# MoE token lists: six of the eight one-hots of places per token tile on ScalarE, the rest on VectorE

## The edit

ScalarE gets a program of its own in this block. For each token tile it writes |place - iota| into the buffers of the choices 0 to 5 (six activations of 128x128), waits until they are written, and turns them with one activation over all six (128x768) into max(0, 1 - distance), which is one where the place is equal and zero elsewhere. VectorE makes the one-hots of places of choices 6 and 7 only, and all eight of the tile numbers as before. ScalarE waits with t for the matmuls of t - 2, as VectorE does, and TensorE waits for both. The matmuls and the buffers stay as they are.

```diff
--- before.py
+++ after.py
@@ -1790,6 +1790,7 @@
 RW = 8
 RY = 4
 RC = 8
+ACT_K = 6
 
 
 def moe_stage(core, w, x_rows, y_rows, slot_row, coef8):
@@ -1966,11 +1967,30 @@
                     pe.matmul(ps[:, 4, 256:256 + NE], ones_b[0:NE, :], ahead[:, :], start=True, stop=True)\
                       .then_inc(sem("bases_ready"), 1)
                     for t in range(NT):
+                        pe.wait_ge(sem("places_ready"), t + 1)
                         pe.wait_ge(sem("hot_ready"), t + 1)
                         for k in range(TOPE):
                             last = pe.matmul(ps[:, 5, 0:NTILE], hot_place[:, t % 2, k, :], hot_tile[:, t % 2, k, :],
                                              start=(t == 0 and k == 0), stop=(t == NT - 1 and k == TOPE - 1))
                         last.then_inc(sem("placed"), 1)
+
+                @block.scalar
+                def _(act):
+
+                    def distances(t):
+                        if t >= 2:
+                            act.wait_ge(sem("placed"), t - 1)
+                        for k in range(ACT_K):
+                            last = act.activation(hot_place[:, t % 2, k, :], iota[:, 0:P], ACT.Abs, scale=-1.0,
+                                                  bias=place[:, t, k:k + 1])
+                        last.then_inc(sem("distances_ready"), 1)
+
+                    act.wait_ge(sem("place_found"), 1)
+                    for t in range(NT):
+                        distances(t)
+                        act.wait_ge(sem("distances_ready"), t + 1)
+                        hot = hot_place[:, t % 2, 0:ACT_K, :]
+                        act.activation(hot, hot, ACT.Relu, scale=-1.0, bias=1.0).then_inc(sem("places_ready"), 1)
 
                 @block.vector
                 def _(dve):
@@ -2003,14 +2023,15 @@
                     chain(dve.tensor_copy(slot_row[:, :, :], slot[:, :, :]))
                     dve.tensor_scalar(place_u[:, :, :], slot_row[:, :, :], P - 1, None, ALU.bitwise_and)
                     chain(dve.tensor_scalar(tile_u[:, :, :], slot_row[:, :, :], 7, None, ALU.logical_shift_right))
-                    dve.tensor_copy(place[:, :, :], place_u[:, :, :])
+                    dve.tensor_copy(place[:, :, :], place_u[:, :, :]).then_inc(sem("place_found"), 1)
                     chain(dve.tensor_copy(tile_f[:, :, :], tile_u[:, :, :]))
                     for t in range(NT):
                         if t >= 2:
                             dve.wait_ge(sem("placed"), t - 1)
                         for k in range(TOPE):
-                            dve.tensor_scalar(hot_place[:, t % 2, k, :], iota[:, 0:P], place[:, t, k:k + 1], None,
-                                              ALU.is_equal)
+                            if k >= ACT_K:
+                                dve.tensor_scalar(hot_place[:, t % 2, k, :], iota[:, 0:P], place[:, t, k:k + 1], None,
+                                                  ALU.is_equal)
                             last = dve.tensor_scalar(hot_tile[:, t % 2, k, :], iota[:, :], tile_f[:, t, k:k + 1],
                                                      token[:, t:t + 1], ALU.is_equal, ALU.mult)
                         last.then_inc(sem("hot_ready"), 1)
```

## The program it belongs to

```python
def _L0_ffn_ref(hidden_states, router_w, e_bias, Wg, Wu, Wd, SWg, SWu, SWd):
    x = hidden_states.reshape(-1, orig_shape[-1])
    topk_idx, topk_w = _route(x, router_w, e_bias)      # 8 of 64 experts per token
    coef = jnp.zeros((T, E)).at[jnp.arange(T)[:, None], topk_idx].add(topk_w)
    g = jnp.einsum('th,ehi->tei', x, Wg)
    u = jnp.einsum('th,ehi->tei', x, Wu)
    h = jax.nn.silu(g) * u * coef[:, :, None]
    moe_out = jnp.einsum('tei,eih->th', h, Wd)
    shared = jax.nn.silu(x @ SWg) * (x @ SWu) @ SWd
    return (moe_out + shared).reshape(orig_shape)
```

## Where the time went without the edit

| what | value |
|---|---|
| time, median of 3 | 3170.84 us (3167.89 to 3186.72) |
| the profiled execution: time, span | 3162.55 us, 3160.8 us |
| granted TensorE clock, mean of the span | 0.902 of full speed |
| busy share of the span: PE, DVE, ACT, POOL | 79%, 56%, 30%, 37% |
| matmuls of the table (L1971) | 256 records for 128 matmuls, from 1057.2 us to 1119.3 us |
| one-hots of places (L2012), of tiles (L2014) | 128 each, median duration 370 and 465 ns, from 1053.1 us to 1116.4 us |
| VectorE's waits in that loop for the matmuls of t - 2 | 0.9 us, once |
| ScalarE in that loop | no instruction; 109.16 us idle until 1128.81 us |
| granted clock in 1053 to 1057, 1057 to 1085, 1085 to 1116 us | 0.50, 0.93, 1.00 |

### Profiler output for the unedited kernel

One profiled execution on the slowest core, in us unless ns is written; L12 is line 12 of the kernel. 1 busy time (PEld: TensorE's weight loads), 2 busy tenths in 40 slices (PEclk: granted clock), 3 DMA queues, 4 the chain that ended last, 5 costly groups with the idle time before them and its releaser, 6 DMA issues. The chain is left out here.

```text
span 3160.8 us, 55073 instructions
## 1 busy us (share of the span) xinstructions
PE 2485.8 (79%) x21854; PEld 1931.3 (61%) x21854; DVE 1777.3 (56%) x4141; ACT 942.3 (30%) x1781; POOL 1163.8 (37%) x827
## 2 busy tenths in 40 slices
PE   4889898858873588887478889289983978969797
PEld 2566676645662567787435556256661877968696
DVE  2668777734434833342246775222327796978854
ACT  2664746313331022221145555122211202111010
POOL 0678788930000044443252330000000553544453
PEclk9999999979895899999779999689986989989898
DMA  2010101020001079999831110501100000000000
GB/s 96 21 41 14 54 1 54 1 71 21 21 1 41 1 238 315 307 327 255 245 93 35 46 41 2 217 20 42 42 1 1 2 2 2 2 2 2 2 2 28
DMA packets 100588, 213.96 MB, mean 68 GB/s; under 512 B 14708, under 2 KB 55928, under 8 KB 97912
## 3 DMA queue, kind: packets, MB, share of 16 engines
q1 hardware_dynamic: 78776, 151.95, 13.8%
q0 software_dynamic: 16528, 53.17, 5.9%
q10 hardware_dynamic: 5040, 5.47, 0.5%
HBM read 181.01 MB, written 29.53 MB: 67 GB/s over the span
## 5 line engine op out<-in xcount | busy, mean ns | idle before, releaser
L2495 POOL TENSOR_TENSOR pr_hot_w<-pr_hot_tile,pr_w_parts 128x512 bf16<-128x512 bf16 x192 | 324.4, 1715 | 257.7 <-DVE pr_hot_tile L2578 257.7
L550 DVE TENSOR_TENSOR_SCAN ssm_h<-ssm_dA,ps 128x1024 f32<-128x1024 f32 x128 | 290.9, 2280 | 142.7 <-PE ps L256 119.9
L525 POOL TENSOR_TENSOR ssm_h<-ssm_h,ssm_c_all 128x1024 f32<-128x1024 f32 x128 | 310.5, 2426 | 149.5 <-DVE ssm_h L550 149.2
L2041 POOL DMA_INDIRECT moe_xg<-x_rows_scratch,moe_token_row x192 | 187.6, 977 | 325.0 <-PE ps L2057 186.6
L256 PEld LDWEIGHTS ps<-ssm_diag_b,ssm_uT 128*128 128x128 f32 x2048 | 253.6, 196 | 58.4 <-issue 45.1
L2366 PE MATMUL ps<-pr_xT_old,pr_down 128*128 128x128 f32 x2048 | 251.4, 284 | 26.2 <-issue 16.6
L2366 PEld LDWEIGHTS ps<-pr_xT_old,pr_down 128*128 128x128 f32 x2048 | 244.6, 199 | 33.9 <-issue 33.0
L256 PE MATMUL ps<-ssm_diag_b,ssm_uT 128*128 128x128 f32 x2048 | 256.5, 280 | 9.7 <-DVE ssm_h L550 9.7
L2073 PE MATMUL ps<-moe_xgT,moe_weights 128*128 128x128 f32 x1536 | 199.5, 285 | 59.6 <-DMA moe_weights<-L_ffn_experts_dram 53.0
L2393 PE MATMUL ps<-pr_up,pr_act_h 128*128 128x256 f32 x1024 | 232.4, 389 | 9.4 <-DVE pr_act_h L2593 9.4
L2073 PEld LDWEIGHTS ps<-moe_xgT,moe_weights 128*128 128x128 f32 x1536 | 186.7, 199 | 70.9 <-issue 38.8
(11 more groups left out here) (335 smaller groups left out, 4453.5 us busy)
## 6 DMA issues: line engine op xcount, KB each, us to landing
moe_weights<-L_ffn_experts_dram SPq DMA_DIRECT2D x192, 384.0 KB, 6.0
y_rows_scratch<-moe_y SPq DMA_DIRECT2D x96, 256.0 KB, 6.5
ssm_c_all<-xdbl_scratch SPq DMA_DIRECT2D x16, 1024.0 KB, 4.7
ga_cT<-ctx_T_dram SPq DMA_DIRECT2D x4, 1601.0 KB, 6.5
ca_cT<-ctx_T_dram SPq DMA_DIRECT2D x4, 1601.0 KB
ca_cN<-ctx_dram SPq DMA_DIRECT2D x4, 1536.0 KB
sa_flipped<-rel_rows_scratch SPq DMA_DIRECT2D x1, 4096.0 KB, 17.2
pr_down<-L_ffn_down_T_dram POOLq DMA_DIRECT2D x1, 4096.0 KB, 19.4
```

The source lines that it names most:

```text
L525: pool.tensor_tensor(hs, hs, c_all[:, HS * part:HS * (part + 1), :], ALU.mult)\
L550: dve.tensor_tensor_scan(h[:, s % RING, :, :].rearrange("p s t -> p (s t)"), dA[:, s % RING, :, :].rearrange("p s t -> p (s t)"), ps[:, HS ...
L2041: pool.indirect_dma_start(xg[:, i % RX, :], None, x_rows[:, :], bass.IndirectOffsetOnAxis(ap=token_row[:, i:i + 1], axis=0))\
L2495: last = pool.tensor_tensor(hot_w[:, r % 2, part, :, :], hot_tile[:, r % 2, :, :], w_parts[:, part, q, c * CG:(c + 1) * CG].unsqueeze(2) . ...
```

## Forecast, written ahead of the run

VectorE was taken to bound the 66.2 us table loop; 2.9 + 15 x 2.93 + 2.87 = 49.7 us saves 16.5, less 2 for the half clock, so 14.5 us: 3156 us, range 3144 to 3172.

## On the chip

Run time stayed within half a per cent, down by 0.44%.

The kernel after takes 3154.12 us, median of nine (3149.09 to 3165.77); the kernel before, run beside it nine times, 3170.84 us (3159.09 to 3186.72). The ratio is 0.9956, with a 95% interval from 0.9940 to 0.9972: faster by 0.44%, some 9 to 19 us of 3170.84.

The account below looks back on a forecast made before the run.

Parts of the forecast that it names:

- Step 1: In the table-building loop, VectorE sets the pace at about 3.95 us per token tile; each one-hot costs it 0.21 us.
- Step 2: In the loop, ScalarE's six 128x128 activations take 1.85 us and one of 128x768 0.84 us: 2.7 us per tile.
- Step 3: In the loop, two buffer sets couple the engines: two tiles cost 2.9 + 2.87 + 0.1 us, one 2.93.
- Step 4: At the loop's start, TensorE at half clock is no longer hidden behind VectorE: 2 us of the saving given back.
- Step 5: Rival in the loop: two table loads of 1.28 us per tile, time 3192 us; slower by over 1% given 0.03.
- Step 6: Behind the loop, engines meet and the gather waits for the table, so the 14.5 us saving reaches the end.

## Afterwards

### Why the prediction was right

**The main cause.** The loop that builds the table of tokens went from 66.2 to 51.7 us, 14.5 us less, since VectorE, which had set its pace alone with 3.89 us per token tile, lost six one-hots of 0.2 us each. Of these 1.2 us per tile 1.0 was realised, as the new pace is 2.91 us. In the kernel before, two tiles in a row started 3.89 us apart, and TensorE waited for VectorE ahead of each:

```profile
1085.34 2.87 PE L1971 MATMUL ps<-dp_hot_tile,dp_hot_place 128*128 128x192 f32 x16 [1.02 <-DVE dp_hot_tile L2014]
...
1089.23 2.06 PE L1971 MATMUL ps<-dp_hot_tile,dp_hot_place 128*128 128x192 f32 x11 [1.02 <-DVE dp_hot_tile L2014]
```

The time fell from 3170.84 to 3154.12 us, 16.7 us by the medians, with an interval from 9 to 19 us that holds the 14.5. Two runs with other shares bear this out: with three of the eight one-hots on ScalarE the tile took 3.30 us (loop 57.9 us), which is VectorE's 3.9 less three times 0.2; with all eight it took 3.43 us (loop 59.3 us), and TensorE then waited for ScalarE.

**Step 1, VectorE bounds the loop, and each one-hot costs it 0.21 us.** Right. It was read from the distance between two starts (1053.13 to 1053.34 us), not from the median duration of 370 ns: six times 0.37 would have given 2.2 us per tile, and the true relief is 1.2. The 3.95 us per tile from which it was taken off was slightly high: the distance from tile to tile was 3.89 us, and the rest was mostly VectorE's one wait of 0.9 us, spread over 16 tiles.

**Step 2, ScalarE's price, 2.7 us per tile.** Right: six activations of 128x128 took 1.86 us (1.85 forecast), the one of 128x768 took 0.84 us (0.84 forecast). The first came from a row of another stage with the same shape, the second was estimated between rows of 512 and 2048 elements.

**Step 3, the new pace is a coupling, not an engine.** Right: 2.93 us per tile was forecast and 2.91 measured. With two sets of buffers for the one-hots the making of a tile, 2.94 us, starts when the matmuls of the tile two before, 2.87 us, end, and the two in a row give the 5.82 us for two tiles that the trace shows:

```profile
1082.93 5.55 PE L1973 MATMUL ps<-dp_hot_tile,dp_hot_place 128*128 128x192 f32 x32 [0.27 <-DVE dp_hot_tile L2035]
1084.44 0.28 DVE L2033 TENSOR_SCALAR dp_hot_place<-moe_iota,dp_place 128x128 f32<-128x128 f32 x1
1084.59 0.84 ACT L1993 ACTIVATE dp_hot_place<-dp_hot_place 128x768 f32<-128x768 f32 x1
...
1085.81 1.83 DVE L2035 TENSOR_SCALAR dp_hot_tile<-moe_iota,dp_tile_f,moe_token 128x192 f32<-128x192 f32 x6 [0.31 <-PE ps L1973]
```

The pauses of 0.27 us are small, and "TensorE sets the pace" would look as good here. The run with a third set of buffers decides between them: the pauses vanish, and the loop takes 47.1 us. It also shows where a size was off. Each engine's own pace had been put at 2.7 to 2.9 us, while TensorE without any pause needed 2.62 us per tile at the full clock. That did not touch the forecast for two sets, in which the 2.87 us of a tile, with the end of its last matmul, is the right term.

**Step 4, 2 us added for the clock at half at the start of the loop.** Right in cause; the size came out too, but no sum stood behind it, so that is in part luck. The granted clock was 0.50 when the matmuls began at 1069 us and until after 1073 us, and the first 32 records took 7.73 us and not 5.55. VectorE then waited 2.6 us for them, where in the kernel before it had lost 0.9 us. With 40 extra matmuls that kept TensorE busy up to the loop the clock was 1.00 throughout, and the loop took 49.45 us and not 51.73: the price is 2.3 us, and the 49.7 us forecast without it are met within 0.3 us. The Trainium skill, in "TensorE: Matmul & The Clock Gate", section "Part 1: The HAM clock gate (the "warmup" mystery)", has the array at 1.2 GHz when it comes from idleness and at 2.4 GHz once it has been busy; the 0.50 and 1.00 of this trace agree.

**Step 5, the rival that ScalarE's two functions need two table loads per tile.** It would have made the time 3192 us, 21 us more. That is 0.7% above the kernel before, outside the forecast range but still within 1%, so the 3% given to "slower by over 1%" did not cover it. It did not happen: the trace has 18 table loads of 1283 ns before and 18 after, none in the loop. The evidence given against it covered half of it: an earlier stage ran an absolute value between an exponential and a logarithm without a load, but the kernel before has no max(0, x) (relu) on ScalarE. For relu the forecast was right without a row to show it. The Trainium skill, in "ScalarE: Activation LUTs", section "Table sets: the hidden batching unit", puts relu and the absolute value in every set; the trace agrees.

**Step 6, all of it reaches the end.** Right, within what the whole times can show. The engines meet behind the loop and the gather waits for the table. With every one-hot of the kernel before made twice the loop grew by 63.8 us and the time by 60.2 us (ratio 1.0206, interval 1.0158 to 1.0253, which is 50 to 80 us). An effect of a few us behind the loop can be excluded neither by this nor by the change's own interval of 9 to 19 us. The first pair of traces alone could mislead, as their spans differ by only 7.8 us: the state-space stage, which is the same code, was 10 us longer in the one after (the loop began 12.8 us later), and the expert stage 7 us shorter. In six further kernels with some edit, five of them with ScalarE's help, the loop began between 1054.8 and 1057.5 us and not at 1065.9, and the state-space stage took 562.9 to 567.3 us, between the 560.5 and 570.5 of the first pair. In these and the kernel after, the expert stage ran from 422.3 to 430.8 us in no order by the edit. Nothing here ties either difference to the change.

### What to carry to other kernels

Cost one engine's share by the distance from start to start in a row of equal instructions, and a handover between two engines by buffers as a chain: making plus using, divided by the number of buffer sets, set against each engine's own pace; the longest of them is the new time per tile, once no engine has a lead left over from the start of the loop. Once work is moved from the engine that bounds a loop, the next gain may be one more set of buffers away: 4.6 us here, against 14.5 for the move itself. When a change is worth half a per cent, compare the loop in the two traces, not the spans, and read other stages only over several kernels.

### What the runs showed of the hardware

- The granted clock fell late. In the run with 24 extra matmuls ahead of the loop TensorE stood idle for 4.1 us; the clock was still 1.00 in all of them, fell to 0.50 only when the loop's own matmuls, from 1059.76 us on, were running (mean of 0.67 from 1060 to 1062 us), and was back from about 1064 us on. With this filler, which ended too early, the loop was 0.6 us shorter; with 40 matmuls, which ended within 0.6 us of the loop's own, 2.3 us.
- With the one-hots made twice TensorE worked in bursts with pauses of 2.3 to 3.6 us between them, and the granted clock had a mean of 0.70 between 1080 and 1130 us, where a tile's matmuls took 4.15 to 5.49 us and not 2.87. All of it but the last tile's 2.6 us lay hidden behind VectorE. In the kernel before, with pauses of 1.0 us, the clock was 1.00 from 1085 to 1116 us.
- In the trace before, the durations of VectorE's one-hots of places grew from 0.29 us at the start of the loop to 0.42 us at its end, with the same 0.48 to 0.49 us from pair to pair throughout; after VectorE's one wait, at 1061.87 us, they were back at 0.29 us from 0.31. In the loops with ScalarE's help, and in the one with everything made twice, they did not grow. What lengthens them stays open; the pace was not touched.
